# The MLP's second layer in three rounded passes, and the spread of h_a between ScalarE's two roundings of x's units

## The edit

Layer 2 of the MLP takes fp32r operands: for each of its groups 12 matmuls (4 tiles by high-high, low-high, high-low) stand for 4 plain ones. ScalarE writes a rounded copy of each layer-1 group and of layer 2's weights, and VectorE subtracts for the low parts; all of them lie in the loop's `high` and `low` buffers. In the loop's step, `spread_a` moves from behind ScalarE's rounding of `l0` 1 to ahead of it.

```diff
+        top1_high, top1_low = [[t[k // PAIR][:, k % PAIR, :] for k in range(T1 // 128)] for t in (high, low)]
...
-                    yield (top2[:, m, h], [(wt2_sb[:, k, cols], top1[:, k, h]) for k in range(T1 // 128)],
-                           ACT.Relu, bt2_sb[:, m:m + 1], 128)
+                    operands = [(w[:, k, cols], top1_high[k][:, h]) for k in range(T1 // 128) for w in (wt2_high, wt2_low)]
+                    operands += [(wt2_high[:, k, cols], top1_low[k][:, h]) for k in range(T1 // 128)]
+                    yield (top2[:, m, h], operands, ACT.Relu, bt2_sb[:, m:m + 1], 128)
...
@@ VectorE, behind the last sums1 @@
+            for n in range(TOP1_GROUPS):
+                m, h = n % (T1 // 128), slice(n // (T1 // 128) * BANK, (n // (T1 // 128) + 1) * BANK)
+                if n < TOP_EARLY:
+                    dve.wait_ge(top1_high_made, n + 1)
+                else:
+                    dve.wait_ge(top_free, n + 1)
+                dve.tensor_tensor(top1_low[m][:, h], top1[:, m, h], top1_high[m][:, h].bitcast(f32),
+                                  ALU.subtract).then_inc(top1_low_made, 1)
+                if n == TOP1_GROUPS // HALVES - 1:
+                    dve.wait_ge(wt2_high_made, 1)
+                    dve.tensor_tensor(wt2_low, wt2_sb, wt2_high.bitcast(f32), ALU.subtract).then_inc(wt2_low_made, 1)
...
@@ TensorE, top() @@
+                    if TOP1_GROUPS <= n < LAYER2_END and (n - TOP1_GROUPS) % (TOP2_GROUPS // HALVES) == 0:
+                        pe.wait_ge(wt2_low_made, 1)
+                        pe.wait_ge(top1_low_made, ((n - TOP1_GROUPS) // (TOP2_GROUPS // HALVES) + 1) * TOP1_GROUPS // HALVES)
...
@@ ScalarE, step() @@
                 if exists(ahead(c)):
                     high_part(ahead(c), ("l0", 0))
-                    high_part(ahead(c), ("l0", 1))
                 if exists(after(c)):
                     spread_a(after(c))
+                if exists(ahead(c)):
+                    high_part(ahead(c), ("l0", 1))
...
@@ ScalarE, top() @@
+                    elif TOP_EARLY <= n < TOP1_GROUPS:
+                        k, h = top1_part(n)
+                        act.activation(to, acc_top[n % TOPS][0:m, :], func, bias=bias)
+                        act.activation(top1_high[k][:, h], acc_top[n % TOPS][0:m, :], func, bias=bias).then_inc(top_free, 1)
...
+                    if n == TOP1_GROUPS // HALVES - 1:
+                        act.activation(wt2_high, wt2_sb, ACT.Copy).then_inc(wt2_high_made, 1)
...
@@ ScalarE, behind relu_out1 of the last chunk @@
+            act.wait_ge(top_free, TOP_EARLY)
+            for n in range(TOP_EARLY):
+                k, h = top1_part(n)
+                act.activation(top1_high[k][:, h], top1[:, k, h], ACT.Copy).then_inc(top1_high_made, 1)
             top(TOP_EARLY, TOP_GROUPS)
```

More of the change, by code:

```diff
@@ L111, in dlrm_tower @@
         assert FULL0 + STAGED < PAIR * COLS // OUTS
-        assert BATCH == COLS and T1 // 128 <= BACK and T2 // 128 + 2 <= FRONT
+        assert BATCH == COLS and T1 // 128 <= BACK and T2 // 128 + 2 <= FRONT and T1 // 128 // PAIR == LOWS < HIGHS
         top1 = back[:, 0:T1 // 128, :]
         top2 = front[0][:, 2:2 + T2 // 128, :]
+        top1_high, top1_low = [[t[k // PAIR][:, k % PAIR, :] for k in range(T1 // 128)] for t in (high, low)]
         wt1_0 = front[0][0:FEATS0 + DENSE, 0, 0:T1]
         wt1_1 = front[0][:, 0, T1:2 * T1]
-        wt2_sb = front[0][:, 1, :].rearrange("p (k n) -> p k n", n=T2)
+        wt2_sb, wt2_high, wt2_low = [t.rearrange("p (k n) -> p k n", n=T2)
+                                     for t in (front[0][:, 1, :], high[T1 // 128 // PAIR][:, 0, :], high[T1 // 128 // PAIR][:, 1, :])]
         y_sb = x4[0:1, :]
@@ L170, in dlrm_tower @@
         top_free = sem("top_free")
+        wt2_high_made = sem("wt2_high_made")
+        wt2_low_made = sem("wt2_low_made")
+        top1_high_made = sem("top1_high_made")
+        top1_low_made = sem("top1_low_made")
         y_out = sem("y_out")
@@ L900, in step, with top1_part @@
                     high_part(ahead(c), ("l0", 0))
-                    high_part(ahead(c), ("l0", 1))
                 if exists(after(c)):
                     spread_a(after(c))
+                if exists(ahead(c)):
+                    high_part(ahead(c), ("l0", 1))
+            def top1_part(n):
+                m, h = n % (T1 // 128), n // (T1 // 128)
+                return m, slice(h * BANK, (h + 1) * BANK)
             def top(lo, hi):
```

## The computation

```python
e = jnp.stack([tbl_f[ids[:, f]] for f in range(32)], axis=1)          # 1024 x 32 x 64
def cin(x0, Ws, bs):                                                  # W0: 128 x 1024, W1: 128 x 2048
    h, finals = x0, []
    for i in range(2):
        z = jnp.einsum('bhd,bmd->bhmd', h, x0).reshape(batch, -1, 64)
        out = jax.nn.relu(jnp.einsum('bcd,oc->bod', z, Ws[i]) + bs[i][None, :, None])
        if i == 0:
            h = out[:, :64, :]; finals.append(out[:, 64:, :])
        else:
            finals.append(out)
    return jnp.sum(jnp.concatenate(finals, axis=1), axis=-1)          # 1024 x 192
h = jnp.concatenate([cin(e, (W0, W1), (b0, b1)), dense_ctx], axis=1)  # 1024 x 208
h = jnp.maximum(h @ W_top1 + b_top1, 0.0)                             # 512
h = jnp.maximum(h @ W_top2 + b_top2, 0.0)                             # 256
y = h @ W_top3                                                        # 1
```

## The kernel as it stood

| what | value |
|---|---|
| device time | 1980.08 us (1979.9 to 1981.59) |
| profiled execution: its own time, its span | 1980.44 us, 1978.6 us |
| TensorE, VectorE, ScalarE, GpSimd busy | 99%, 96%, 93%, 90% of the span |
| mean granted TensorE clock | 0.998 of full speed |
| starts of unit `b` 2 on VectorE in four chunks in a row | 997.36, 1027.01, 1057.32, 1086.98 us |
| VectorE's waits for GpSimd's `low`, line 368 | 10.2 us in all, 21 times |
| TensorE's waits for ScalarE's h_a, line 821 | 6.3 us in all, 19 times |
| ScalarE's idle time before an eviction of MLP layer 1, from the fourth on | 1.03 us each |

### Its profile

One profiled execution on the slowest core, in us unless ns is written; L12 is line 12 of the kernel. 1 busy time (PEld: TensorE's weight loads), 2 busy tenths in 40 slices (PEclk: granted clock), 3 DMA queues, 4 the chain that ended last, 5 costly groups with the idle time before them and its releaser, 6 DMA issues.

```text
span 1978.6 us, 28691 instructions
## 1 busy us (share of the span) xinstructions
PE 1954.2 (99%) x7222; PEld 1354.8 (68%) x7222; DVE 1907.5 (96%) x1040; ACT 1835.9 (93%) x3668; POOL 1776.7 (90%) x954
## 2 busy tenths in 40 slices
PE   7999999999999999999999999999999999999999
PEld 3577677677676776676776676676676776776764
DVE  5999999999999999999999999999999999999993
ACT  4999999999999999999999999999999999999983
POOL 3799999999999999999999999999999999999952
PEclk9999999999999999999999999999999999999999
DMA  7544544544544544544544544545545545445420
GB/s 253 187 180 172 202 178 172 207 176 173 206 176 174 205 176 175 206 174 177 204 173 178 200 172 175 199 172 186 188 179 189 185 173 194 183 170 203 178 107 0
DMA packets 103106, 355.08 MB, mean 179 GB/s; under 512 B 23537, under 2 KB 64529, under 8 KB 78898
## 3 DMA queue, kind: packets, MB, share of 16 engines
q1 hardware_dynamic: 93842, 344.90, 46.6%
q0 software_dynamic: 8192, 8.40, 1.6%
q10 hardware_dynamic: 1056, 1.59, 0.2%
HBM read 313.25 MB, written 16.78 MB: 167 GB/s over the span
## 4 chain that ended last, share of the span: by engine, by line
DVE 28%; POOL 23%; issue 22%; PE 13%; DMA 11%; ACT 2%; DVEq 1%; POOLq 0%; SPq 0%; ACTq 0%
POOL low L368 15%; PE acc L665 11%; DMA front<-x_twice 10%; DVE cut L555 10%; DVE whole L555 9%; POOL gath L355 5%; DVE low L588 5%; DVE low_one L588 4%; POOL low_one L368 2%; DVE feats L594 1%; POOL squares_low L376 1%; ACT high L786 1%; PE h_b L752 1%; PE h_a L752 1%; DMA cut<-x_twice 0%
## 5 line engine op out<-in xcount | busy, mean ns | idle before, releaser
L368 POOL TENSOR_TENSOR low<-cut,high 128x1024 fp32r<-128x1024 f32 x504 | 1197.3, 2407 | 88.9 <-ACT high L786 57.1
L786 ACT ACTIVATE high<-cut 128x2048 fp32r<-128x2048 f32 x378 | 711.9, 1919 | 25.9 <-PE acc L665 10.0
L665 PE MATMUL acc<-whole,w_sb 128*128 128x512 f32 x1260 | 571.1, 592 | 0.0
L665 PE MATMUL acc<-high,w_high 128*128 128x512 f32 x1512 | 499.0, 411 | 7.7 <-ACT h_a L821 6.3
L665 PE MATMUL acc<-high,w_low 128*128 128x512 f32 x1512 | 468.7, 391 | 0.0
L355 POOL DMA_INDIRECT gath<-in_tables,rows_sb x256 | 380.0, 1485 | 69.9 <-issue 62.4
L665 PE MATMUL acc<-low,w_high 128*128 128x512 f32 x1512 | 432.6, 408 | 2.1 <-POOL low L368 2.0
L665 PEld LDWEIGHTS acc<-whole,w_sb 128*128 128x128 f32 x1260 | 238.0, 189 | 226.2 <-issue 211.2
L665 PEld LDWEIGHTS acc<-high,w_high 128*128 128x128 f32 x1512 | 280.7, 188 | 108.4 <-issue 42.6
L665 PEld LDWEIGHTS acc<-low,w_high 128*128 128x128 f32 x1512 | 283.8, 188 | 90.7 <-issue 21.3
L665 PEld LDWEIGHTS acc<-high,w_low 128*128 128x128 f32 x1512 | 283.8, 188 | 63.0
(11 more groups left out here) (67 smaller groups left out, 1774.8 us busy)
## 6 DMA issues: line engine op xcount, KB each, us to landing
front<-x_twice SPq DMA_DIRECT2D x126, 1024.0 KB, 5.5
back<-x_twice SPq DMA_DIRECT2D x63, 2048.0 KB, 7.4
x<-x_twice SPq DMA_DIRECT2D x63, 512.0 KB, 3.7
x_twice<-gath SPq DMA_DIRECT2D x126, 128.0 KB, 1.7
squares_parts<-squares_high SPq DMA_DIRECT2D x504, 32.0 KB, 3.4
squares_parts<-squares_low SPq DMA_DIRECT2D x252, 32.0 KB, 1.8
gath<-in_tables,rows_sb POOLq DMA_INDIRECT x256, 3.4
front<-x_twice SPq DMA_DIRECT2D x4, 512.0 KB, 6.9
```

The source lines that it names most:

```text
L368: op = pool.tensor_tensor(l[:, e, :], made(c, unit)[:, e, :], h[:, e, :].bitcast(f32), ALU.subtract)
L665: last = pe.matmul(acc[:, cols], w, x[:, cols], start=start, stop=stop)
L786: act.activation(h[:, 0:n, :], made(c, unit)[:, 0:n, :], ACT.Copy).then_inc(high_made, 1)
```

## A guess before measuring

The prediction took a loop of waits through VectorE, ScalarE and GpSimd to bound the chunk loop, and TensorE the tail. 1980.1 + 47 - 2.9 gave about 2024 us, with 2006 to 2036 us to hold it 8 times in 10.

## On the chip

The kernel now needs 2.6% more time.

The changed kernel takes 2032.38 us, the median of 6 runs (2030.22 to 2035.0), against 1980.45 us before (also 6 runs): ratio 1.0264, 95% interval 1.0253 to 1.0275. The profiled execution took 2031.39 us, with a span of 2029.6 us, 51.0 us more than before; the granted clock is 1.0 of full speed.

A forecast was written before the change was run, and what follows sets the result against it.

The forecast's parts named there:

- The ring: Chunk loop, VectorE to ScalarE to GpSimd and back: a loop of waits of 30.65 us, 0.78 over 29.87, in about 61 chunks: +47 us.
- strongest way to the other side: Chunk loop: GpSimd or ScalarE has slack, `b` 2 starts no later, time near 1974 us; chance of faster by over 0.2%: 0.10.
- The term that was mis-sized: Chunk loop: the moved spread lengthens each chunk from 29.87 to 30.65 us, 0.78 us in about 61 chunks, +47 us.
- ScalarE's leg: Chunk loop: 8.8 us to the first rounding, then 1.86, 2.15 and 1.87 us; GpSimd would start at 1023.15.
- The tail: MLP layer 2, TensorE setting the pace: 48 rounded passes take 10.8 us instead of 13.7 us, -2.9 us.
- The prediction's reason: Tail: extra roundings and subtractions done before TensorE leaves layer 1, ScalarE having about 1 us free before each eviction there.
- The earlier h_a: Chunk loop: relieves only short TensorE waits, since VectorE needs h_a later anyway; no gain counted in the sum.

## Afterwards

### Why the prediction was right, and where it was off

**Main cause.** The kernel became slower, 1980.45 to 2032.38 us, because the spread of h_a (2.17 us) was put ahead of ScalarE's rounding of x's second unit (`l0` 1), on a ring of waits in which every leg waits for the one before: VectorE from its product `b` 2 (h_b with shifted x) to `a` 3 (the last product that reads h_a in a chunk), ScalarE from there to that rounding, GpSimd's subtraction of the unit, and `b` 2 again, which needs the buffer that GpSimd reads. The ring takes 11.12 + 14.84 + 4.81 = 30.77 us in the trace after, and the chunk 30.78 us instead of 29.87. With ScalarE's order of before and the MLP's layer 2 rounded the kernel took 1976.86 us; with ScalarE's new order and layer 2 in f32 it took 2038.22 us.

**The ring, foretold, held.** The prediction said that the rounding, and with it GpSimd and `b` 2, would come later; slack in the loop that takes this up (then about 1974 us) was its strongest way to the other side. The slack didn't suffice: VectorE's waits for GpSimd went from 10.2 us to 64.7 us, in 62 chunks. Some slack was there, and the forecast counted it, with a rounding 2.2 us later and GpSimd 1.15 us later: in the old order the rounding ended at 1020.90 us and GpSimd began at 1022.00, held by a subtraction of VectorE, which leaves 1.10 us, room for half of the spread and not for the whole. With only the first half (1.08 us) ahead of the rounding the kernel took 1982.12 us. It is a ring and not only a late start: with one of the unit's two tiles left out of GpSimd's work in the loop (2.41 us) the changed kernel took 1963.61 us, no `b` 2 waited, and the chunk was 29.65 us. The Trainium skill (Perfetto Trace Analysis, Optimization Strategy) says that the same gap repeating on the engine that should be busy can mean too few buffers; the trace agrees in kind, since each of the 62 waits, about 1.0 us, is for one of three buffers. A fourth buffer wasn't tried.

**The term that was mis-sized.** The ring was put at 30.65 us, 0.78 us over the old chunk of 29.87 us, so +47 us; it was 30.77 us and the chunk 30.78 us, 0.91 us over, so about +55 us. ScalarE's leg, from its lift of x into h_a to GpSimd's start, came out 0.14 us longer than it was put, VectorE's 0.03 us longer and GpSimd's 0.04 us shorter. ScalarE's leg had been put from this row of the old trace to 1023.15:

```profile
1008.45 1.03 ACT L811 ACTIVATE h_a<-x 128x1024 f32<-128x1024 f32 x1 [0.22 <-DVE whole L555]
```

Rounding, spread and rounding were put at 1.86, 2.15 and 1.87 us. The roundings were priced by the old order, in which two of 1.92 us stood behind one another and took 3.72 us together, the second starting 1.80 us after the first. In the new order each is followed by something else and no longer overlaps: rounding to spread is 1.95 us, spread to rounding 2.19, and the last rounding takes 1.91. The Trainium skill (ScalarE: Activation LUTs, What ACT_TABLE_LOAD costs) says that ACTIVATEs behind one another overlap by about 93 ns; the two like roundings agree roughly (2 x 1.92 - 3.72 = 0.12 us), but between a rounding and a spread the trace shows no overlap, nor between the two instructions of the spread (1.08 us each, 2.17 us together). So the forecast of 2024 us was 8 us low, although its range held the result.

**The tail, foretold, held.** The rounded passes in the MLP's layer 2 were put at -2.9 us. The stretch from layer 1's last quarter to layer 3 went from 17.26 to 14.42 us, -2.84 us, and the rounded layer 2 with ScalarE's order of before gave -3.35 us (ratio 0.9982, 0.9972 to 0.9992). The prediction's reason also held: the weights' subtraction ended at 2008.58 + 1.22 = 2009.80 us, ahead of layer 2's first matmul at 2012.14.

**The earlier h_a relieved only short waits, as foretold.** TensorE's 6.3 us of waits for the spread are gone, and its weight loads wait 84.6 us for GpSimd's subtractions instead, where they had waited 3.7 us before.

**The sum.** 54.5 us more of VectorE's waits and 2.84 us less tail make 51.7 us; the spans differ by 51.0 us.

### What to carry to other kernels

When an instruction is moved on an engine that has idle time, don't price it by that engine's load: find whose buffer the delayed result frees, and follow the waits until they close. The moved time counts only as far as the ring exceeds the next limit: half of the spread (1.08 us a chunk) ahead of the rounding cost 5.3 us in all, and the whole of it (2.17 us a chunk) about 55 us. Price the moved instruction between its new neighbours, since what overlapped in the old order may not in the new one.

### What was unexpected

GpSimd was a limit already in some chunks: of the kernel before, every third chunk was longer, such as the one of 30.31 us (1027.01 to 1057.32) instead of 29.65, with VectorE waiting 0.44 us for GpSimd. The gathers (GpSimd's issues of the embedding fetches) differ between these chunks: they took GpSimd 7.53 us (1044.94 to 1052.47) in that chunk and 6.72 us (1014.72 to 1021.44) in the one before. With one tile less on GpSimd the chunks took 29.65 us and the kernel 1963.61 us, 0.8% under the kernel before, where the best complete kernel here (layer 2 rounded, ScalarE's order of before) is 0.2% under it. That test doesn't single out the gathers. Why a gather takes 0.95 us at one time and 1.9 us or more at another was not tested.
